# Offset-attention store in 112 and 13 rows, matrix loads in blocks of 32, 32, 32, 16 and 13, and its constants prepared two stages sooner

## The chip, the cores and the metric

The kernel runs on one core of one Trainium2 chip. The metric is the device time of one execution in microseconds. The engines are TensorE (PE, its weight loads PEld), VectorE (DVE), ScalarE (ACT), GpSimd (POOL) and SyncE (SP), which here only issues transfers; each follows its own instruction list and meets the others at semaphores.

## The reference, cut to what matters

A tokenizer, two layers of attention and experts, each added to h. The part that the change is about is the attention of the second layer: each position n of a sequence of 125 looks only at the positions n - o, for 36 offsets o (0 to 32, 48, 64 and 96).

```python
j = pos[None, :] - deltas[:, None]
valid = j >= 0
km = kg * (1.0 + scale_embed)[None, None, :, None, :]       # keys gathered at j
eff_pb = pos_bias + DISP_COS_KERNEL * disp_amp[None, :]
scores = jnp.einsum('bhnd,bhond->bhon', q, km) / math.sqrt(HD) + eff_pb.T[None, :, :, None]
attn = jax.nn.softmax(jnp.where(valid[None, None], scores, -jnp.inf), axis=2)
out = jnp.einsum('bhon,bhond->bhnd', attn, vg) * if_gain[None, :, None, None]
gate = jax.nn.sigmoid(x @ W_gate + b_gate)
return out_flat * gate @ W_out + b_out
```

64 sequences of 125 positions, 128 channels, 8 heads.

## The kernel before, in words

Eight stages run one after the other, each a block of five instruction lists with a barrier behind it: tokenizer, attention, router logits, choose, expert choice, offset attention, dispatch, top1. h stays in SBUF (H) except where the expert choice adds to it in DRAM (h_rows). Every stage has semaphores of its own, and SP clears those of the stage before (clear_old) at the head of its list, ahead of all of its transfers: 19 in attention, 34 in router logits, 15 in choose, 35 in expert choice, 17 in offset attention, 52 in dispatch, 36 in top1.

**Offset attention** (line 1619 on) works on 16 groups of four sequences; in turn g each engine does parts of up to five groups, in an order written out by hand. ACT loads 13 constants at the start (lines 2063 to 2078), DVE splits the biases, scales w_out and fills sum_w and bias (2283 to 2313), POOL masks bias (1835, 1841), and PE, ACT and DVE wait for all that. ACT's list begins with the normalization of groups 0 and 1, and then copies the transposes of group 0 (keep_zT). Then, for a group: PE makes z transposed, queries and keys; DVE and POOL multiply queries by shifted keys (products, 2208 and 1865); PE sums them per head and offset (1939); DVE adds the bias; PE turns the scores so that positions lie on partitions; DVE subtracts the maximum, ACT takes exponentials (2124). The probabilities probs are rows per position n with 36 offsets. The values need them as matrices over (m, n), so SP stores them to DRAM along diagonals (along_diagonals, lines 1802 to 1811: one transfer for the 33 near offsets with 125 rows, each of 33 pieces of 128 B, and one for each of three far offsets), waits until all have landed, and loads the matrices back (as_matrices, 1813 to 1819) in row blocks of 32, 32, 32 and 29; the block that begins at row m has its columns from m on. PE multiplies them with the values two turns after the group's products (values, 1968), then come division, gate and projection. Two buffers p = 0, 1 alternate by group. In PE's list of a turn, the values of group g - 2 come ahead of the queries of group g + 1, for which DVE's and POOL's next products wait. After the last group the list drains: the values of groups 14 and 15 come with no new products beside them.

H comes in at the start in five pieces of groups, each as two transfers of 112 and 13 rows (SPANS).

**Expert choice** (1376 on): for each of 8 experts POOL issues 8 indirect gathers and 8 indirect scatters, PE multiplies, ACT applies Gelu, DVE copies, adds and weighs. **Choose** (1000 on): DVE searches thresholds, POOL makes constants first and numbers one-hot matrices later.

**Top1** (2693 on): 40 tiles of 256 slot rows, four buffers. SP waits for the result of tile i - 4, loads the row number of tile i from SBUF into a register (value_load, 2747), and issues the transfer (2748); PE transposes, multiplies into hidden and out of it; DVE copies the expert's weights, and makes the result.

Of the kernel before, what the change touches and what calls it, by code (L numbers as in the profile page):

```python
# [36 lines left out]
SPARE = EMPTY_TILE + TILE  # L37

# [76 lines left out]
def stage_tokenizer(T):  # L115
# [6 lines left out]
    with ExitStack() as ctx:  # L122
# [54 lines left out]
        def _(sp):  # L177
            T.clear_old(sp)
            for dst, src in ((w_proj[:], t["w_proj"]), (w_pwT[:], t["w_pwT"]), (w_dw[:], t["w_dw"]),
# [4 lines left out]
                sp.dma_start(dst, src).then_inc(weights_in, 16)  # L184

# [142 lines left out]
def stage_attention(T):  # L328
# [15 lines left out]
    with ExitStack() as ctx:  # L344
# [104 lines left out]
        def _(sp):  # L449
            T.clear_old(sp)  # L450
# [382 lines left out]
def stage_router_logits(T):  # L833

    nc, t, sem = T.nc, T.t, T.sem
    with ExitStack() as ctx:
# [34 lines left out]
        def _(sp):  # L871
            T.clear_old(sp)
            sp.dma_start(w_router[:], t["w_router"]).then_inc(weights_in, 16)
# [126 lines left out]
def stage_choose(T):  # L1000
# [17 lines left out]
    NCH = B // PB  # L1018
    STEPS = 16
    with ExitStack() as ctx:  # L1020
# [5 lines left out]

        logit = sb("ch_logit", [128, C])
# [58 lines left out]
        consts = sem("ch_consts")  # L1086
        small = sem("ch_small")
# [36 lines left out]
        def _(sp):  # L1124
            T.clear_old(sp)
            sp.dma_start(logit[:], T.logits.rearrange("e (r c) -> (e r) c", r=R)).then_inc(loaded, 16)
# [11 lines left out]
        def _(pool):  # L1138
# [20 lines left out]

            def number_sequences(c, p):  # L1160
# [7 lines left out]
            with pool.Fori(0, NCH // 2) as k:  # L1168
# [4 lines left out]
        def _(pe):  # L1173
# [33 lines left out]
            with pe.Fori(0, NCH // 2) as k:  # L1207
# [18 lines left out]
        def _(act):  # L1226
# [10 lines left out]
            with act.Fori(0, NCH // 2) as k:  # L1237
# [4 lines left out]
        def _(dve):  # L1242
# [119 lines left out]
            with dve.Fori(0, NCH // 2) as k:  # L1362
# [13 lines left out]
def stage_expert_choice(T):  # L1376
# [11 lines left out]
    with ExitStack() as ctx:  # L1388
# [5 lines left out]

        w1 = [sb(f"ec_w1{p}", [D, F]) for p in range(2)]
# [15 lines left out]

        biases_in = sem("ec_biases_in")
# [19 lines left out]
        def _(sp):  # L1432
            T.clear_old(sp)
# [10 lines left out]
            load(0, 1)  # L1444
            with sp.Fori(1, E // 2) as w:
# [98 lines left out]
        def _(act):  # L1544
            def gelus(w, p, s):
# [20 lines left out]
        def _(dve):  # L1566
# [39 lines left out]

            dve.wait_ge(biases_in, 32)
# [11 lines left out]
def stage_offset_attention(T):  # L1619
# [16 lines left out]
    NO = len(OFFS)  # L1636
# [3 lines left out]
    CHUNK = 16  # L1640
    NCH = (NO + CHUNK - 1) // CHUNK
    LAST = NO - CHUNK * (NCH - 1)

# [3 lines left out]
    PIECES = [(0, 1), (1, 2), (2, 4), (4, 8), (8, NG)]  # L1647
    LAST_OF = [max(u for u in range(NU) if UNITS[u][1] == c) for c in range(NCH)]
# [3 lines left out]
    with ExitStack() as ctx:  # L1652
# [6 lines left out]
        w_qk = sb("oa_w_qk", [D, 2, D])  # L1659
        w_vg = sb("oa_w_vg", [D, 2, D])  # L1660
        w_out = sb("oa_w_out", [D, D])
# [1031 lines left out]
def stage_top1(T):  # L2693
# [11 lines left out]
    with ExitStack() as ctx:  # L2705
# [36 lines left out]
        def _(sp):  # L2742
# [8 lines left out]
            for a in range(4):  # L2751
                load(0, a)
# [210 lines left out]
```

## Time and profile before

| | us |
|---|---|
| median of 3 runs | 1596.55 (1595.9 to 1599.22) |
| profiled execution | 1596.98 |
| its span | 1595.1 |
| offset attention, about | 818 to 1278 |
| top1, about | 1401 to 1595 |

Times in the profile are microseconds from the span's start. Engines without a number at the granted clock run at their own; PEclk is the share of full speed that TensorE was granted. A row of the timeline reads: start, duration, engine, line, operation, output and inputs, count; in brackets the idle time of the engine before it and what ended it. "SPq" is SP's queue of issued transfers: the duration there is the issue, not the transfer.

### The profile page before, as it was taken

The numbers are of one execution on the slowest core, as the hardware profiler recorded it, in microseconds if no ns is written. First come the engines' busy times: TensorE is split into PE (matmuls) and PEld (weight loads), VectorE is DVE, ScalarE is ACT, GpSimd is POOL, SyncE is SP. The second block draws the span as 40 slices with busy tenths as digits, with TensorE's granted clock in tenths as the row PEclk, the third lists the DMA queues.
The fourth block names the chain that finished last, engine by engine and source line by source line (L and its number), as shares of the span: only waits on it lengthen the run. The fifth ranks groups of instructions, "written<-read, shape, count | busy, mean of one in ns | idle before, by whom it ended". The sixth has DMA issues, their size and how long they took to land. (4 is left out here: it accounts for less than half of the span.)

```text
span 1595.1 us, 29637 instructions
## 1 busy us (share of the span) xinstructions
PE 1074.5 (67%) x8217; PEld 710.6 (45%) x8217; DVE 884.7 (55%) x2349; ACT 575.6 (36%) x1629; POOL 1001.7 (63%) x929
## 2 busy tenths in 40 slices
PE   5438988986611117665606799999998555369996
PEld 4415555554111114444502355555455355257875
DVE  4738888886867971111115676676676143224442
ACT  2339888883100222221202333333332044134442
POOL 4948787783300557777747897887895057724454
PEclk9859999997855557888857999999999755579998
DMA  2120000001600104434360444344344242523331
GB/s 65 45 84 26 1 0 0 0 1 48 165 7 0 7 2 101 68 54 65 36 114 13 68 80 83 61 83 84 61 84 85 48 165 83 149 67 88 87 91 37
DMA packets 159872, 96.00 MB, mean 60 GB/s; under 512 B 99577, under 2 KB 152325, under 8 KB 158660
## 3 DMA queue, kind: packets, MB, share of 16 engines
q1 hardware_dynamic: 141077, 73.68, 21.4%
q0 software_dynamic: 16896, 21.23, 6.5%
q8 instruction: 30, 0.49, 0.1%
q10 hardware_dynamic: 1839, 0.36, 0.1%
q14 instruction: 30, 0.25, 0.1%
HBM read 53.95 MB, written 42.22 MB: 60 GB/s over the span
## 5 line engine op out<-in xcount | busy, mean ns | idle before, releaser
L1865 POOL TENSOR_TENSOR oa_prod_pool<-oa_q,oa_k 128x1680 f32<-128x1680 f32 (+7 forms) x128 | 297.3, 2365 | 54.2 <-ACT oa_q L2101 42.1
L510 POOL TENSOR_TENSOR at_probs<-at_probs,at_inv_sum 125x500 f32<-125x500 f32 x128 | 127.8, 1019 | 44.9 <-DVE at_inv_sum L790 44.7
L2764 POOL DMA_INDIRECT out_dram<-tp_result,tp_token x80 | 83.0, 1038 | 110.1 <-DVE tp_result L2873 97.9
L2208 DVE TENSOR_TENSOR oa_prod_dve<-oa_p_q,oa_k 128x1728 f32<-128x1728 f32 (+1 forms) x64 | 127.9, 2003 | 6.9 <-ACT oa_k L2108 6.8
L1968 PE MATMUL oa_p_zk<-oa_dense,oa_v_ones 125*32 125x125 f32 x1024 | 91.7, 529 | 38.9 <-DMA oa_dense<-diagonals 38.4
L1475 POOL DMA_INDIRECT h_rows<-ec_y,ec_rows_out x64 | 100.6, 1572 | 24.3 <-issue 22.9
L1164 POOL TENSOR_TENSOR ch_numbers<-ch_hot_lo,ch_seq_no 125x2048 bf16<-125x2048 bf16 x8 | 42.5, 5314 | 105.5 <-DVE ch_hot_lo L1359 105.5
L2836 ACT ACTIVATE tp_hidden<-tp_p_hidden,tp_now 128x256 f32<-128x256 f32 x160 | 70.5, 473 | 74.3 <-PE tp_p_hidden L2789 74.3
L710 ACT ACTIVATE at_probs<-at_p_s,at_neg_top 125x125 f32<-125x125 f32 x256 | 91.5, 402 | 0.0
L1551 ACT ACTIVATE ec_hidden<-ec_p_hidden,ec_b_now 128x512 f32<-128x512 f32 x64 | 43.6, 687 | 122.9 <-PE ec_p_hidden L1508 122.6
L707 ACT ACTIVATE at_probs<-at_p_s,at_neg_top 125x125 f32<-125x125 f32 x256 | 72.6, 374 | 41.9 <-DVE at_neg_top L779 41.8
L779 DVE TENSOR_REDUCE at_neg_top<-at_p_s 125x4 f32<-125x500 f32 x128 | 79.7, 664 | 11.1 <-PE at_p_s L589 10.9
L589 PE MATMUL at_p_s<-at_k_heads,at_q 64*125 64x500 f32 x256 | 72.5, 641 | 19.6 <-ACT at_probs L710 9.3
L2799 PE MATMUL tp_p_y<-tp_now,tp_hidden 128*128 128x128 f32 x640 | 79.9, 278 | 0.4
L600 PE MATMUL at_p_st<-ident,at_probs 125*125 125x125 f32 x512 | 76.7, 289 | 3.5 <-issue 2.9
L2789 PE MATMUL tp_p_hidden<-tp_xT,tp_now 128*128 128x256 f32 x320 | 77.7, 387 | 1.1 <-ACT tp_xT L2828 0.6
L1968 PEld LDWEIGHTS oa_p_zk<-oa_dense,oa_v_ones 125*32 125x32 f32 x1024 | 42.2, 141 | 79.0 <-DMA oa_dense<-diagonals 31.5
L2799 PEld LDWEIGHTS tp_p_y<-tp_now,tp_hidden 128*128 128x128 f32 x640 | 74.5, 192 | 5.8 <-issue 5.5
L1462 POOL DMA_INDIRECT ec_x<-z_rows,ec_rows_in x64 | 61.5, 961 | 23.3 <-issue 17.1
L2489 POOL DMA_INDIRECT slot_rows<-di_rows,di_slot x64 | 62.2, 972 | 21.1 <-issue 20.8
L1939 PE MATMUL oa_p_sc<-oa_prod_pool,oa_sum_w 128*32 128x372 f32 (+19 forms) x640 | 68.9, 525 | 4.6 <-POOL oa_prod_pool L1865 4.6
L600 PEld LDWEIGHTS at_p_st<-ident,at_probs 125*125 125x125 f32 x512 | 62.5, 190 | 19.5 <-issue 17.9
(352 smaller groups left out, 2653.7 us busy)
## 6 DMA issues: line engine op xcount, KB each, us to landing
tp_rows<-slot_rows SPq DMA_DIRECT2D x40, 258.0 KB, 2.8
diagonals<-oa_probs SPq DMA_DIRECT2D x16, 515.6 KB
oa_dense<-diagonals SPq DMA_DIRECT2D x16, 500.0 KB
oa_dense<-diagonals SPq DMA_DIRECT2D x16, 372.0 KB
experts<-in_m_pack_dram SPq DMA_DIRECT2D x1, 4112.0 KB, 17.1
ec_w<-in_e_w_dram SPq DMA_DIRECT2D x16, 256.0 KB, 3.4
diagonals<-at_zeros SPq DMA_DIRECT2D x2, 1953.1 KB
oa_dense<-diagonals SPq DMA_DIRECT2D x16, 244.0 KB
```

What stands on the lines that cost most here:

```text
L510: pool.tensor_tensor(probs[f][:], probs[f][:], over(inv_sum[:, b, half * HALF:(half + 1) * HALF], L, 2), ALU.mult).then_inc(divided, 1)
L600: last = pe.transpose(p_st[f % 2][:, j, :], probs[f][:, j, :], T.ident[0:L, 0:L])
L707: last = act.activation(probs[f][:, j, :], scores_of(p, f)[:, j, :], ACT.Exp, bias=neg_top[:, b, h:h + 1], scale=-1.0)
L710: last = act.activation(probs[f][:, j, :], scores_of(p, f)[:, j, :], ACT.Exp, bias=neg_top[:, b, h:h + 1], scale=-1.0, accum_out=row_sum[: ...
L779: dve.tensor_reduce(neg_top[:, b, half * HALF:(half + 1) * HALF], scores_of(p, f), AX_X, ALU.min).then_inc(top_done, 1)
L1475: pool.indirect_dma_start(out=T.h_rows, out_offset=bass.IndirectOffsetOnAxis(ap=rows_out[:, s:s + 1], axis=0), in_=y[p][:, s, :], in_offse ...
L1865: last = pool.tensor_tensor(prod_pool[SLOT[u]][:, a:e, :, lo:L], query_window(q_sb[p], e - a, lo), key_window(p, e - a, first, lo), ALU.mult)
L1968: last = pe.matmul(p_zk[32 * q:32 * q + 32, 2 * j + half, :], v_ones[p][:, b, h, :], dense[p][:, :, b * NH + h], start=True, stop=True)
L2208: last = dve.tensor_tensor(prod_dve[SLOT[u]][:, a:e, :, lo:L], query_window(p_q, e - a, lo), key_window(p, e - a, first, lo), ALU.mult)
L2764: pool.indirect_dma_start(out=T.out_rows, out_offset=bass.IndirectOffsetOnAxis(ap=token[a][:, s:s + 1], axis=0), in_=result[a][:, s, :], i ...
L2789: pe.matmul(p_hidden[c][:, 0:TILE], now[a][:, W1 + c * 128:W1 + (c + 1) * 128], xT[p][:], start=True, stop=True).then_inc(hidden_made, 1)
L2799: last = pe.matmul(p_y[p][:, s, :], hidden[p][:, c, s * 128:(s + 1) * 128], now[a][:, W2 + c * D:W2 + (c + 1) * D], start=(c == 0), stop=( ...
```

## The change

Four things. The skewed store of the near offsets becomes two transfers, rows 0 to 112 and 112 to 125 (STORES counts them), and the matrix loads become five (BLOCKS). The 13 constant loads and their preparation by DVE move into the expert choice, and the mask of the bias into the choose stage on POOL; their tiles belong to the tower now, and the offset attention only names them. SP clears old semaphores behind the stage's first transfers. In top1, SP loads the row number before it waits for the result. Also, the moments wait for the shift ahead of bn_stats instead of ahead of bn_aggr, and DVE's memsets of keys and values count into `cleared`.

In the expert choice (the clears move in the same way in every stage):

```diff
         @block.sync
         def _(sp):
-            T.clear_old(sp)
             sp.dma_start(b1[:], t["e_b1"]).then_inc(biases_in, 16)
...
             load(0, 0)
             load(0, 1)
+            T.clear_old(sp)
...
         @block.scalar
         def _(act):
+            for dst, src in ((T.o_w_qk[:], t["o_wqkv"][:, 0:2 * D].rearrange("d (j e) -> d j e", j=2)),
...
+                act.dma_start(dst, src).then_inc(offset_in, 16)
...
+            def clear_offsets():
+                dve.memset(T.o_sum_w[:], 0.0).then_inc(o_zeroed, 1)
+                dve.memset(T.o_bias_rows[:], 0.0).then_inc(o_zeroed, 1)
+                dve.memset(T.o_ones_rows[:], 0.0).then_inc(o_zeroed, 1)
+                dve.wait_ge(o_zeroed, 3)
+                dve.memset(T.o_ones_rows[0:3, :], 1.0).then_inc(o_zeroed, 1)
+
+            def prepare_offsets():
+                dve.wait_ge(offset_in, 16 * 13)
+                dve.tensor_copy(part[0][:], biases[:]).then_inc(o_split, 1)
...
+                dve.tensor_tensor(T.offset_bias[:], T.offset_bias[:], over(bias_col[:], L, 2), ALU.add
+                                  ).then_inc(o_biased, 1)
+
+            clear_offsets()
             dve.wait_ge(biases_in, 32)
             take_weights(0, 0)
             keep_xT(0, 0, 0)
             keep_xT(0, 0, 1)
+            prepare_offsets()
             steps(0, 0)
```

In choose, on POOL behind its own constants:

```diff
+            pool.memset(offset_bias[:], 0.0).then_inc(bias_masked, 1)
+            pool.wait_ge(bias_masked, 1)
+            for c in range(NCH - 1):
+                pool.affine_select(out=offset_bias[:, c, :], in_=offset_bias[:, c, :], compare_op=ALU.is_ge, fill=-1e30,
```

In the offset attention:

```diff
+    BLOCKS = ((0, 32), (32, 64), (64, 96), (96, 112), (112, L))
+    STORES = len(SPANS) + NO - NLOC
+    LOADS = len(BLOCKS)
...
-                sp.dma_start(bass.AP(d.tensor, (PAD - OFF_LOCAL) * row, [[row + col, L], [row, NLOC], [1, BH]]),
-                             probs[p][:, 0:NLOC].rearrange("n o b h -> n o (b h)")).then_inc(skewed[p], 16)
+                for lo, hi in SPANS:
+                    sp.dma_start(bass.AP(d.tensor, (PAD - OFF_LOCAL) * row + lo * (row + col),
+                                         [[row + col, hi - lo], [row, NLOC], [1, BH]]),
+                                 probs[p][lo:hi, 0:NLOC].rearrange("n o b h -> n o (b h)")).then_inc(skewed[p], 16)
...
-                for m in range(0, L, 32):
-                    e = min(m + 32, L)
+                for m, e in BLOCKS:
                     sp.dma_start(dense[p][m:e, m:L, :], T.diagonals[p][PAD + m:PAD + e, m:L]).then_inc(dense_in[p], 16)
...
-            pe.wait_ge(weights_in, 16 * 13)
-            pe.wait_ge(scaled, 7)
-            pe.wait_ge(split, 8)
...
-            act.wait_ge(weights_in, 16 * 13)
-            act.wait_ge(cleared, 2)
+            act.wait_ge(cleared, 3)
...
                 dve.memset(k_sb[i][:, 0:PAD], 0.0)
-                dve.memset(v_ones[i][:], 1.0)
-            dve.memset(sum_w[:], 0.0)
-            dve.memset(bias[:], 0.0).then_inc(bias_steps, 1)
...
+                dve.memset(v_ones[i][:], 1.0).then_inc(cleared, 1)
```

In top1:

```diff
         def _(sp):
-            T.clear_old(sp)
 
             def load(w, a):
                 i = 4 * w + a
                 row = sp.value_load(T.tile_row[0:1, bass.ds(i, 1)], min_val=0, max_val=EMPTY_TILE)
+                if at_least(w, 1):
+                    sp.wait_ge(result_done, i - 3)
                 sp.dma_start(rows[a][:], T.slot_rows[bass.ds(row, TILE), :].rearrange("(s n) c -> n s c", n=128)
                              ).then_inc(rows_in[a], 16)
 
             for a in range(4):
                 load(0, a)
+            T.clear_old(sp)
             with sp.Fori(1, NTILES // 4) as w:
                 for a in range(4):
-                    sp.wait_ge(result_done, 4 * w + a - 3)
                     load(w, a)
```

## Rows read from the trace of the kernel before

**Rows 1.** Busy time in stretches: length, PE, PEld, DVE, ACT, POOL, PEclk, DMA share, GB/s.

```profile
818.00:1278.00 460.00, 381.21 (x3076) 203.11 (x3076) 282.14 (x539) 126.26 (x289) 330.38 (x199) 0.92 0.42 74
...
1071.00:1094.10 23.10, 23.10 (x192) 12.35 (x192) 16.74 (x33) 7.55 (x19) 20.12 (x13) 1.00 0.46 78
```

**Rows 2.** Timeline, the start of the offset attention.

```profile
823.74 0.81 DVE L2194 BATCH_NORM_STATS2 oa_stats<-H 125x6 f32<-125x128 f32 x4
824.96 0.38 ACTq L2077 DMA_DIRECT2D oa_biases<-in_o_bqk_dram  x1
826.64 0.20 POOL L1854 TENSOR_TENSOR oa_shift_by<-oa_neg_mean,oa_rstd 125x4 f32<-125x4 f32 x1
836.11 1.65 ACT L2087 ACTIVATE oa_z<-H,oa_shift_by,oa_rstd 125x128 f32<-125x128 f32 x4 [54.40 <-DMA oa_biases<-in_o_bqk_dram]
841.97 0.55 DVE L2313 TENSOR_TENSOR oa_bias<-oa_bias,oa_bias_col 128x375 f32<-128x375 f32 x1
847.06 0.55 ACT L2095 COPY oa_zT<-oa_p_zk 128x500 f32<-128x500 f32 x1
850.58 18.37 POOL L1865 TENSOR_TENSOR oa_prod_pool<-oa_q,oa_k 128x1680 f32<-128x1680 f32 x8 [1.74 <-ACT oa_k L2108]
```

**Rows 3.** The page's costliest groups, the values matmuls; then single ones from the timeline.

```profile
L1968 PE MATMUL oa_p_zk<-oa_dense,oa_v_ones 125*32 125x125 f32 x1024 | 91.7, 529 | 38.9 <-DMA oa_dense<-diagonals 38.4
...
1096.23 2.87 PE L1968 MATMUL oa_p_zk<-oa_dense,oa_v_ones 125*32 125x125 f32 x32 [2.10 <-DMA oa_dense<-diagonals]
...
1240.02 2.87 PE L1968 MATMUL oa_p_zk<-oa_dense,oa_v_ones 125*32 125x125 f32 x32 [7.12 <-DMA oa_dense<-diagonals]
...
1261.87 2.89 PE L1968 MATMUL oa_p_zk<-oa_dense,oa_v_ones 125*32 125x125 f32 x32 [13.12 <-DMA oa_dense<-diagonals]
```

**Rows 4.** Timeline of SP: issues of one group's store and loads, and the last store.

```profile
1071.75 0.27 SPq L1806 DMA_DIRECT2D diagonals<-oa_probs  x1
...
1084.53 1.55 SPq L1819 DMA_DIRECT2D oa_dense<-diagonals  x4
...
1234.84 0.27 SPq L1806 DMA_DIRECT2D diagonals<-oa_probs  x1
```

**Rows 5.** GB/s in 40 slices of 95:125 (zero fill), 1071:1085 (store), 1084:1098 (load), 523:531 (choose).

```profile
GB/s 115 104 133 117 125 117 117 120 117 120 115 123 104 120 120 120 117 117 117 112 120 120 117 115 120 115 117 117 120 117 117 115 115 117 120 112 142 112 115 117
...
GB/s 0 0 0 0 29 68 68 68 65 59 54 54 52 54 54 54 53 54 53 54 53 54 52 54 53 54 54 54 52 55 54 53 45 46 10 8 0 0 0 0
...
GB/s 0 0 0 0 594 137 0 640 91 0 272 272 68 476 0 67 290 156 201 11 21 21 21 21 32 21 32 21 32 21 21 32 0 14 68 68 68 65 63 52
...
GB/s 0 0 0 0 0 12 62 54 47 49 53 53 48 48 44 51 54 51 55 58 61 59 56 58 57 46 29 20 11 5 8 28 32 27 27 16 0 0 0 0
```

**Rows 6.** Waits in top1 (us in total, times, longest), and the chain through SP.

```profile
PE tp_p_xT L2779 <- DMA tp_rows<-slot_rows: 40.5, 17, 31.4
...
1478.68 0.36 DVE tp_result L2873
1479.14 0.27 SPq L2747
...
1479.85 2.78 DMA tp_rows<-slot_rows
```

**Rows 7.** Timeline, the starts of attention and of dispatch.

```profile
94.61 0.20 POOL L482 TENSOR_TENSOR at_var_eps<-at_mv,eps 125x4 f32<-125x4 f32 x1 [7.33 <-DMA at_b_agg<-in_b_agg_dram]
...
1278.22 0.16 DVE L2593 MEMSET di_ones_row<- 1x125 f32 x1 [0.37 <-PEq L1652]
...
1281.38 0.36 SPq L2435 DMA_DIRECT2D di_w_gate<-in_r_w_dram  x1
```

**Rows 8.** Timeline, the first expert of the expert choice on DVE and POOL.

```profile
620.15 0.30 DVE L1575 COPY ec_weight<-ec_x 128x8 f32<-128x8 f32 x1 [7.27 <-DMA ec_x<-z_rows,ec_rows_in]
...
624.99 0.69 DVE L1597 TENSOR_TENSOR ec_y<-ec_plus_b,ec_weight 128x512 f32<-128x512 f32 x1
...
630.46 1.64 POOL L1475 DMA_INDIRECT h_rows<-ec_y,ec_rows_out  x1 [1.05 <-issue]
```

More of the change, by code:

```diff
@@ L37 @@
 SPARE = EMPTY_TILE + TILE
+NO = len(OFFS)
+CHUNK = 16
+NCH = (NO + CHUNK - 1) // CHUNK
+LAST = NO - CHUNK * (NCH - 1)
 class Tower:
@@ L1017, in stage_choose @@
     PB = 8
-    NCH = B // PB
+    CHUNKS = B // PB
     STEPS = 16
@@ L1158, in _ @@
             pool.wait_ge(consts, 10)
+            pool.memset(offset_bias[:], 0.0).then_inc(bias_masked, 1)
+            pool.wait_ge(bias_masked, 1)
+            for c in range(NCH - 1):
+                pool.affine_select(out=offset_bias[:, c, :], in_=offset_bias[:, c, :], compare_op=ALU.is_ge, fill=-1e30,
+                                   base=NH * (CHUNK * c - OFF_LOCAL), pattern=[[NH, L]],
+                                   channel_multiplier=1).then_inc(bias_masked, 1)
+            for i in range(1, LAST):
+                rows, far = slice(32 * i, 32 * i + 32), OFFS[CHUNK * (NCH - 1) + i]
+                pool.wait_ge(bias_masked, NCH - 1 + i)
+                pool.affine_select(out=offset_bias[rows, NCH - 1, :], in_=offset_bias[rows, NCH - 1, :],
+                                   compare_op=ALU.is_ge, fill=-1e30, base=-far, pattern=[[1, L]],
+                                   channel_multiplier=0).then_inc(bias_masked, 1)
+            pool.wait_ge(bias_masked, NCH + LAST - 1)
             def number_sequences(c, p):
@@ L1166, in number_sequences @@
                                    ALU.mult).then_inc(seq_numbered, 1)
-            with pool.Fori(0, NCH // 2) as k:
+            with pool.Fori(0, CHUNKS // 2) as k:
                 for p in range(2):
@@ L1206, in _ @@
                 sums(zeros[:, 0:HI], zeros[:], e, start=True, stop=False)
-            with pe.Fori(0, NCH // 2) as k:
+            with pe.Fori(0, CHUNKS // 2) as k:
                 for p in range(2):
@@ L1393, in ps @@
             return ctx.enter_context(nc.psum_tensor(name, shape, dt))
+        T.o_w_qk = T.sb("o_w_qk", [D, 2, D])
+        T.o_w_vg = T.sb("o_w_vg", [D, 2, D])
+        T.o_w_out = T.sb("o_w_out", [D, D])
+        T.o_b_qk = T.sb("o_b_qk", [D, 2])
+        T.o_bias_rows = T.sb("o_bias_rows", [128, 4, D], BF16)
+        T.o_ones_rows = T.sb("o_ones_rows", [128, GT], BF16)
+        T.o_sum_w = T.sb("o_sum_w", [D, NO, 4 * NH])
+        w_out = sb("ec_w_out", [D, D])
+        gain = sb("ec_gain", [D, 1])
+        biases = sb("ec_biases", [3, 4, D])
+        rest = sb("ec_rest", [3, 4, D])
+        part = [sb(f"ec_part{i}", [3, 4, D], BF16) for i in range(2)]
+        bias_acc = sb("ec_bias_acc", [3, 4, D])
+        shift = sb("ec_shift", [D, NO])
+        pos_bias = sb("ec_pos_bias", [128, NCH])
+        cosines = sb("ec_cosines", [128, NCH])
+        amp = sb("ec_amp", [128, 1])
+        bias_col = sb("ec_bias_col", [128, NCH])
         w1 = [sb(f"ec_w1{p}", [D, F]) for p in range(2)]
```

173 lines of the change are left out of this document (67 added, 106 removed).

## The prediction

> **What bounds the kernel now.** I read the stage table first (busy time of each engine between the barriers), then the page's group of the values matmuls, the timeline of TensorE, SP and ACT in the offset attention, the transfer rates of short stretches, and last the waits and the chain of the final stage. The profiled execution took 1596.98 us (span 1595.1 and 1.9 around it), 0.03% above the median of the runs, 1596.55, so I subtract from 1597.0 and read the result as a median; about 0.2% (3.2 us) is what a measurement can tell from no change.
>
> The offset attention (818 to 1278) is the longest stage, with TensorE busy 381 of 460 us. In one turn of its loop (a group of four sequences) TensorE is busy 23.10 of 23.10 us at the full granted clock (1.00, the 2.4 GHz level) [rows 1]. So a turn cannot be shorter than about 23.1 us; the time above that is waits, and they have three places. At the start, ACT's first normalization begins at 836.11 although its statistics were taken at 823.74: it waited for the last constant to land, and products start only at 850.58 [rows 2]. In the loop and the drain, the values matmuls (line 1968) wait 38.4 us for the matrices that go out to DRAM along diagonals and come back [rows 3]. In the last stage TensorE waits 40.5 us for slot rows, 31.4 of it the first, so 9.1 us inside the loop, in 16 waits [rows 6].
>
> **Start of the offset attention.** The change moves 13 constant loads, the masks and the DVE preparation out. What is left in front of the first product is one chain. DVE has only its memsets of keys and values left (they end near 821.1). The first rows of H are issued 1.05 us sooner; before they were in by 823.74 [rows 2], so the first statistics start between 821.1 and 823.7. I take 822.5. Statistics and aggregates take 1.2 us (0.81 and 0.38 with a gap), the four small Pool steps 1.9 with their wait, normalization 1.65 [rows 2]: 827.3. ACT does the second group's normalization before it copies the first transposes; that one waits for the second Pool round (1.7, after 827.3) and takes 1.65, so the copy that was at 847.06 comes at 830.7. From that copy to the first Pool product it was 850.58 - 847.06 = 3.5 us [rows 2]: 834.2. The Pool memset of the first matrix buffer (3.43 us) ends near 832.5 and hides. Gain 850.6 - 834.2 = 16.4; bounds 15.2 (rows of H no sooner than before) and 17.8. I take **16**. The other H pieces are only issued sooner.
>
> **Store and matrix loads.** One group: the store is issued at 1071.75, the loads at 1084.53 (12.8 us later, when all stores had landed), TensorE starts on them at 1096.23: 11.7 us [rows 3, 4]. Together 24.5. TensorE itself arrives 22.4 us after the issue (1096.23 less its wait of 2.10), so it waits 2.10 [rows 3]. The next turn starts late by that and so has hardly a wait: long and short turns alternate.
>
> How wide are these transfers? The zero fill of 125-row pieces runs at about 117 GB/s; the end of the matrix load, which is the 29-row block, runs at 21 to 32, on average 23, for 14 slices of 0.35 us = 4.9 us [rows 5]. 117 is five times 23. The readings fit 125 rows on five engines, 29 rows on one, and 32-row blocks on all 16. Then the store puts 4125 pieces of 128 B, 825 on each of five engines, through at 54 GB/s [rows 5], that is 11.9 ns a piece and engine. With 112 rows on 16 engines (231 pieces each), 13 rows on 13 (33 each) and the three far offsets still on five (75 in all), the busiest has 339 pieces instead of 900: 4.0 us instead of 10.7, with the same 2.1 us around: 6.1 instead of 12.8. Is one engine as fast when 16 work? The choose stage's store of 8000 pieces of 32 B in 112 and 13 rows ran at some 53 GB/s [rows 5], 9.7 ns a piece and engine, so generation and engines bear it. The load loses its tail of 4.9 us and gets about 0.3 back: 7.1. Issue of one store and one load more costs some 0.7 us on SP, behind transfers. Sum 6.1 + 7.1 + 0.2 = 13.4 us for 24.5. Bounds: store 5 to 10, load 6.5 to 9; 11.5 to 19.
>
> All of that range is under 22.4, so the waits of the loop go wholly. They are 38.4 less the last two, which belong to the drain (7.12 and 13.12): **18.1** [rows 3]. What is late next is TensorE's own order (23.1); Pool is busy 20.1 and DVE 16.7 of the 23.1 [rows 1], so neither takes over. Bounds 14 and 18.2.
>
> **Drain.** The last group's store is issued at 1234.84 and its values start at 1261.87: 27.0 us, more than 24.5 because it runs beside the tail of the load before it [rows 3, 4]. With 13.4 it would be 1248.3. TensorE would arrive at 1241.6 (1261.87 - 13.12 - the 7.12 before it), so the transfer still decides: **13.6** more. Bounds 8 and 15.5.
>
> **Constants two stages sooner.** In the expert choice, ACT issues the 13 loads from about 597.4 for some 6.8 us, long before its first activation has its data. DVE gets the memsets (2.2 us, while it waits for rows) and the preparation, 842.5 - 836.1 = 6.4 us [rows 2], between 612.9 and 620.15, where it had 7.27 us idle [rows 8]. It needs the constants by 613.7. They landed 10.8 us after the last issue beside the 4 MB load of H, which here would be 615.0: 1.3 us late [rows 2]. Behind DVE and TensorE stands Pool, which bounds the stage with back-to-back indirect transfers; its first scatter starts at 630.46, 4.8 us after DVE has its data ready (625.68) [rows 8]. That covers the 1.3. I cost it at **0**; bounds -0.5 (less traffic) and +5 (landing twice as late). The masks add about 2.1 us to Pool in the choose stage, ahead of 87 us idle: 0.
>
> **Clears moved behind the first transfers.** SP clears 52 semaphores at the start of dispatch and its first DMA is at 1281.38, against 1278.22 for DVE [rows 7]: some 62 ns each. Attention (19 clears): Pool waits 7.33 us for the last small weight and starts at 94.61 [rows 7], so **1.2** us comes off. Last stage (36): the first transposes wait for the first slot rows (the 31.4) [rows 6], so **2.2**. Choose: 0.2 (DVE waits only 0.24 us for its logits). Router, expert choice, dispatch: another engine is later there, 0. Bounds for all 2 and 4; I take **3.6**.
>
> **Last stage, register load ahead of the wait.** Now a result ends at 1479.04, SP then loads the row number (0.27, from 1479.14), works out the address, and the transfer starts at 1479.85: 0.81 us [rows 6]. The load moved ahead takes 0.4 to 0.7 of these off. The 16 waits total 9.1, mean 0.57, one in about every second tile. I take **9**; bounds 4 and 9.1. Next is TensorE itself.
>
> **Sum.** 16 + 18.1 + 13.6 + 0 + 3.6 + 9 = 60.3. 1597.0 - 60.3 = 1536.7, rounded **1537 us**.
>
> **A rule that speaks against it.** The rows show 117 and 54 GB/s for 125-row transfers against five times 23 [rows 5], which leaves 11 engines free. The Trainium skill, page "DMA: Bandwidth & Descriptors", section "Rules for kernel authors", says of two transfers to disjoint partition halves "Don't bother", as both spread over all engines anyway and serialize. By the rows the store and the load gain 11 us a group; by that rule nothing, and the time is that of the first rival. The trace speaks against the rule for these shapes, since the rates are no full spread.
>
> **Rivals.** (1) The split spreads nothing: the change doesn't do what it says. The waits of [rows 3] stay; left are 16 + 3.6 + 9 = 28.6: **1568 us**. For: small pieces run slowly everywhere; against: the factor of five. (2) The last stage keeps its waits, because SP's address work, not the load of the number, is what is late, or another buffer is: 9 less: **1546**. For: of 0.81 us only 0.27 is plainly the load; against: the mean wait is 0.57 and partial relief shortens each. (3) Constants land late in the expert choice and DVE holds TensorE and then Pool: 5 us less: **1542**. For: 10.8 us after issue; against: 4.8 us of slack on Pool. (4) **Slower**: 16 engines that write 128 B pieces into DRAM get in each other's way, and the store takes longer than 12.8 us. A turn waits on average half of what store plus load exceed 22.4, and the drain the whole. With s the store, the latency L is s + 7.3. Compared with now, 14 turns cost 7 x (L - 22.4) - 18.1 more, the drain L - 27, and 28.6 is gained elsewhere: zero at L = 28.8, s = 21.5. At s = 25 it is some **1625 us**. For: no row shows 128 B stores on 16 engines; against: 32 B pieces at 9.7 ns.
>
> **How the numbers follow.** Forecast 0.72, (1) 0.08, (2) 0.12, (3) 0.05, (4) 0.03. The bounds of the terms added would reach from 1529 to 1558, and not all fall on one side. I take 1526 to 1558, which holds the forecast, (2) and (3) and leaves out (1) and (4). Faster 0.97, same 0.01, slower 0.02: even (1) is 1.8% below, and only (4) beyond its point is slower.
>
> **What would show it.** First product at about 16 us after the stage's start (now 32); store to load about 6 us and load to values about 7; no wait for the matrices in the loop, values every 23.1 us, one wait of some 6 us in the drain; in the expert choice DVE's preparation before 621 with Pool without a gap; in the last stage under 1 us of waits for rows after the first. Wrong would be: values that still wait, a store longer than 10 us, a turn above 23.5, or Pool idle in the expert choice.

## The result

The changed kernel takes 1541.11 us (median; 1538.46 to 1541.79), the kernel before 1597.62 in the same comparison: ratio 0.9643, 95% interval 0.9627 to 0.966. I had forecast 1537 us, with 1526 to 1558 as the range. The profiled execution has a span of 1539.5 us, 55.6 less than before.

| part of the span | before | after | gained | my term |
|---|---|---|---|---|
| up to the expert choice (clears) | 597.4 | 596.2 | 1.3 | 1.4 |
| expert choice | 221.1 | 224.0 | -2.9 | 0 |
| offset attention, start to first Pool product | 32.0 | 16.2 | 15.9 | 16 |
| first product to values of group 13 | 364.4 | 348.0 | 16.4 | 18.1 |
| values of group 13 to the stage's end | 63.2 | 51.8 | 11.4 | 13.6 |
| dispatch | 124.4 | 124.5 | -0.1 | 0 |
| last stage, start to first transposes (clears) | 4.6 | 2.5 | 2.0 | 2.2 |
| last stage, first transposes to its end | 188.0 | 176.4 | 11.6 | 9 |

### The profile page after: what moved, and what is told of

It is laid out like the page before. It is cut to its first block and busy times, and to the rows that moved or that the text cites. A ratio compares the mean times of both kernels' runs of the same rounds, so it can differ in the third digit from the quotient of the medians.

```text
span 1539.5 us, 29668 instructions
## 1 busy us (share of the span) xinstructions
PE 1073.8 (70%) x8217; PEld 713.4 (46%) x8217; DVE 883.4 (57%) x2348; ACT 575.2 (37%) x1629; POOL 1005.8 (65%) x930
## 5 line engine op out<-in xcount | busy, mean ns | idle before, releaser
L2035 PE MATMUL oa_p_zk<-oa_dense,oa_v_ones 125*32 125x125 f32 x1024 | 91.6, 527 | 10.5 <-DMA oa_dense<-diagonals 9.0
L786 DVE TENSOR_REDUCE at_neg_top<-at_p_s 125x4 f32<-125x500 f32 x128 | 79.6, 664 | 10.8 <-PE at_p_s L596 10.8
L1509 POOL DMA_INDIRECT ec_x<-z_rows,ec_rows_in x64 | 62.5, 977 | 23.2 <-issue 16.8
L2006 PE MATMUL oa_p_sc<-oa_prod_pool,o_sum_w 128*32 128x372 f32 (+19 forms) x640 | 70.1, 534 | 4.1 <-POOL oa_prod_pool L1936 4.1
L607 PEld LDWEIGHTS at_p_st<-ident,at_probs 125*125 125x125 f32 x512 | 63.2, 192 | 19.4 <-issue 16.9
L451 DVE COPY at_probsT<-at_p_st 125x500 f32<-125x500 f32 x96 | 61.8, 672 | 17.1 <-PE at_p_st L607 14.0
```

What stands on the lines that cost most here:

```text
L607: last = pe.transpose(p_st[f % 2][:, j, :], probs[f][:, j, :], T.ident[0:L, 0:L])
L786: dve.tensor_reduce(neg_top[:, b, half * HALF:(half + 1) * HALF], scores_of(p, f), AX_X, ALU.min).then_inc(top_done, 1)
L2035: last = pe.matmul(p_zk[32 * q:32 * q + 32, 2 * j + half, :], v_ones[p][:, b, h, :], dense[p][:, :, b * NH + h], start=True, stop=True)
```

## The profile after

The page's group of the values matmuls, then single ones in the timeline (the answer to [rows 3]):

```profile
L2035 PE MATMUL oa_p_zk<-oa_dense,oa_v_ones 125*32 125x125 f32 x1024 | 91.6, 527 | 10.5 <-DMA oa_dense<-diagonals 9.0
...
1000.37 2.86 PE L2035 MATMUL oa_p_zk<-oa_dense,oa_v_ones 125*32 125x125 f32 x32 [0.15 <-ACT oa_k L2160]
...
1219.92 2.86 PE L2035 MATMUL oa_p_zk<-oa_dense,oa_v_ones 125*32 125x125 f32 x32 [8.97 <-DMA oa_dense<-diagonals]
```

Of 38.4 us of waits for the matrices one is left, 9.0 us, that of the last group. In the loop TensorE waits 0.15 us, for ACT. One turn in the stage table (as [rows 1]), 23.20 us with TensorE busy 23.11 of them:

```profile
1000.40:1023.60 23.20, 23.11 (x192) 12.38 (x192) 16.85 (x33) 7.64 (x19) 20.22 (x13) 1.00 0.41 78
```

The timeline of SP (as [rows 4]), a group in the loop and the last one:

```profile
977.89 3.91 SPq L1888 DMA_DIRECT2D diagonals<-oa_probs  x2
981.84 1.44 SPq L1892 DMA_DIRECT2D diagonals<-oa_probs  x3
984.88 2.13 SPq L1901 DMA_DIRECT2D oa_dense<-diagonals  x5
...
1204.28 3.91 SPq L1888 DMA_DIRECT2D diagonals<-oa_probs  x2
1208.24 1.43 SPq L1892 DMA_DIRECT2D diagonals<-oa_probs  x3
1211.26 2.13 SPq L1901 DMA_DIRECT2D oa_dense<-diagonals  x5
```

Store to loads is now 7.0 us (984.88 - 977.89; it was 12.8), loads to values 8.7 (1219.92 - 1211.26; 11.7), together 15.6. The GB/s of the stretch 1204 to 1221 in 40 slices (as [rows 5]): the near store runs at 118 to 186 where it ran at 54, and falls to 62 to 77 at its end, where the far offsets go out; the load has no tail at 21 to 32.

```profile
GB/s 0 0 19 186 135 118 126 137 162 160 75 77 62 65 62 10 0 0 0 301 301 38 527 38 168 280 168 280 92 221 220 115 127 23 0 0 0 0 0 0
```

The start of the offset attention in the timeline (as [rows 2]): statistics at 823.05, normalization 3.2 us later instead of 12.4, products 16.2 us after the stage's first instruction (820.18).

```profile
823.05 0.87 DVE L2243 BATCH_NORM_STATS2 oa_stats<-H 125x6 f32<-125x128 f32 x4 [0.39 <-DMA H<-h_rows]
...
826.25 1.65 ACT L2139 ACTIVATE oa_z<-H,oa_shift_by,oa_rstd 125x128 f32<-125x128 f32 x4 [42.88 <-POOL oa_shift_by L1925]
...
831.30 0.55 ACT L2147 COPY oa_zT<-oa_p_zk 128x500 f32<-128x500 f32 x1
...
836.35 3.77 POOL L1936 TENSOR_TENSOR oa_prod_pool<-oa_q,oa_k 128x1680 f32<-128x1680 f32 x1 [3.27 <-ACT oa_k L2160]
```

Between the last two of these lines TensorE makes queries and keys. Its matmuls for the queries, first in the trace before and then in the trace after:

```profile
847.89 1.00 PE L1907 MATMUL oa_p_q<-oa_zT,oa_w_qk 128*128 128x500 f32 x2
...
832.30 1.87 PE L1974 MATMUL oa_p_q<-oa_zT,o_w_qk 128*128 128x500 f32 x2
```

They are the same two matmuls. From the copy of the transposes to the first product the granted clock was 1.00 before and 0.63 after, and this stretch grew from 3.5 to 5.05 us.

Waits in the last stage (as [rows 6]): 0.8 us after the first wait, instead of 9.1.

```profile
PE tp_p_xT L2794 <- DMA tp_rows<-slot_rows: 30.2, 3, 29.4
```

What did not go as forecast is the expert choice. DVE's preparation runs from 611.56 to 618.02, ahead of its next rows at 619.48, so the constants came in time. But Pool, which bounds the stage, has slow transfers that it hadn't before: a gather of 1.38 us for 0.94 beside the preparation, and from then on about one scatter per expert of 1.8 to 2.0 for 1.55. Timeline of Pool and DVE, the first such place and one of the later ones:

```profile
612.40 0.67 DVE L1682 TENSOR_TENSOR ec_rest<-ec_biases,ec_part 3x512 f32<-3x512 f32 x1
612.52 1.38 POOL L1509 DMA_INDIRECT ec_x<-z_rows,ec_rows_in  x1 [0.30 <-issue]
...
691.58 0.69 DVE L1659 TENSOR_TENSOR ec_y<-ec_plus_b,ec_weight 128x512 f32<-128x512 f32 x1
691.86 1.83 POOL L1522 DMA_INDIRECT h_rows<-ec_y,ec_rows_out  x1 [0.31 <-issue]
```

The same step in the trace before, where the scatter starts 1.23 us after the multiplication, not 0.28:

```profile
690.38 0.69 DVE L1597 TENSOR_TENSOR ec_y<-ec_plus_b,ec_weight 128x512 f32<-128x512 f32 x1
...
691.61 1.55 POOL L1475 DMA_INDIRECT h_rows<-ec_y,ec_rows_out  x1 [0.30 <-issue]
```

## The experiments

My theory from the prediction: a transfer is as wide as its rows divide over the engines, a turn waits only for what store plus load exceed 22.4 us, and the other terms add up beside it. Ratios are to the kernel before, with 95% intervals. The medians come from five sets of runs, in which the kernel before itself took 1593.6 to 1597.9 us, so rows are compared by their ratios and stages and not by their medians. The last three columns are read from one profile of each kernel (us).

| kernel | median | ratio | expert choice | offset attention | last stage from first transposes |
|---|---|---|---|---|---|
| before | | 1 | 221.1 | 459.7 | 188.0 |
| changed | 1541.1 | 0.9643 (0.9627 to 0.966) | 224.0 | 416.0 | 176.4 |
| loads_in_four | 1543.9 | 0.9671 (0.9651 to 0.969) | 224.0 | 417.9 | 176.2 |
| store_in_one | 1544.6 | 0.968 (0.9662 to 0.9697) | 224.1 | 420.8 | 176.4 |
| both_back | 1561.3 | 0.9786 (0.977 to 0.9803) | 224.0 | 439.2 | 175.7 |
| store_64_61 | 1724.4 | 1.0809 (1.0786 to 1.0832) | 224.2 | 599.9 | |
| constants_alone | 1581.2 | 0.9919 (0.9905 to 0.9933) | 224.2 | 442.3 | 187.4 |
| number_after_wait | 1549.8 | 0.9726 (0.9713 to 0.9739) | 223.4 | 415.7 | 187.2 |
| clears_first | 1545.2 | 0.9688 (0.9675 to 0.9701) | 223.7 | 415.0 | 176.1 |
| prepared_last | 1537.2 | 0.9646 (0.9633 to 0.9659) | 224.5 | 413.4 | 176.4 |
| loaded_and_prepared_last | 1537.1 | 0.9634 (0.9619 to 0.9648) | 224.2 | 414.4 | 175.8 |
| sum_in_psum | 1537.8 | 0.9626 (0.9613 to 0.9639) | 221.4 | 413.6 | 178.0 |
| sum_in_psum_before | 1594.7 | 0.9981 (0.9966 to 0.9995) | 220.8 | 456.5 | 188.0 |
| psum_and_prepared_last | 1538.7 | 0.9626 (0.9612 to 0.9639) | 221.4 | 413.2 | 177.5 |

**The load's width alone** (loads_in_four).

```diff
-    BLOCKS = ((0, 32), (32, 64), (64, 96), (96, 112), (112, L))
+    BLOCKS = ((0, 32), (32, 64), (64, 96), (96, L))
```

> The changed kernel with the matrix loads in the old blocks (32, 32, 32 and 29 rows); the store stays in 112 and 13. My theory: a group's way out and back may last 22.4 us before a turn waits for it; it lasts 15.6 now and would last about 18.6 (load 8.7 back to 11.7), so no wait returns in the loop and only the drain pays, 3 us (up to 4.9, the old tail): 1544 us, 1544 to 1546. Rival, each part removes its own share of the waits, whatever the other does: the load is 3.0 of the 8.9 us saved per group, a third of the 27.8 us gained in loop and drain, so 9 us: 1550 us, with waits for the matrices in the loop.

The last group's values wait longer, and its load takes 11.1 us (1225.01 less the issue at 1213.90). Its page's group and that wait:

```profile
L2035 PE MATMUL oa_p_zk<-oa_dense,oa_v_ones 125*32 125x125 f32 x1024 | 91.7, 528 | 12.9 <-DMA oa_dense<-diagonals 11.3
...
1225.01 2.89 PE L2035 MATMUL oa_p_zk<-oa_dense,oa_v_ones 125*32 125x125 f32 x32 [9.62 <-DMA oa_dense<-diagonals]
```

11.3 us in two waits, both in the drain (1.7 and 9.6), none in the loop. The stage takes 1.9 us more than after, nearer to my 3 than to the rival's 9. The seven profiles with the changed store and loads give 413.2 to 416.0 us for the stage, so the 1.9 by itself would say little; what places it is the transfer's 11.1 us and the waits.

**The store's width alone** (store_in_one): `for lo, hi in ((0, L),)` around the near store.

> The changed kernel with the store of the near offsets in one transfer of 125 rows; the loads stay in 32, 32, 32, 16 and 13. My theory: store 12.8 us instead of 6.9, so 12.8 + 8.7 = 21.5 us out and back, still 0.9 below the 22.4 from which a turn waits. So the loop keeps (nearly) all of its gain and the drain pays 5.9: 1547 us; if some turns fall short of the margin up to 1553. Rival, shares that add up: two thirds of 27.8, 18.5 us: 1560 us. A second rival, that one transfer is as wide as two: 1541 us and 7 us from store to load.

Store to loads is 12.7 us again (909.24 to 921.90). The waits of the values are 14.4 us:

```profile
L2036 PE MATMUL oa_p_zk<-oa_dense,oa_v_ones 125*32 125x125 f32 x1024 | 91.7, 528 | 16.0 <-DMA oa_dense<-diagonals 14.4
```

All but 0.2 of it lie in the drain (4.3 and 9.9). 21.0 us out and back (last group, 1205.30 to 1226.30) is below 22.4, and the loop keeps its pace. The stage costs 4.8 us, and the whole kernel 0.0037 of the time before, 5.9 us; not 18.5.

**Both back** (both_back): the two edits together.

> The changed kernel with store and loads both as before (one transfer of 125 rows; blocks of 32, 32, 32 and 29); constants, clears and the register load stay changed. My theory: 24.5 us out and back, 2.1 above 22.4: the waits return in every second turn (16.4 us in the loop) and the drain pays 11.4: 1569 us (the prediction's first rival had 1568 for this). The sum of the two single reversals under my theory is only 9 us; if shares add up, it is the sum of the two single losses here, too.

```profile
L2036 PE MATMUL oa_p_zk<-oa_dense,oa_v_ones 125*32 125x125 f32 x1024 | 91.7, 528 | 33.8 <-DMA oa_dense<-diagonals 33.8
```

Now each of the sixteen turns has its wait, mostly of about 1 us in the loop; before, thirteen had one. Each part alone had cost 1.9 and 4.8 us of the stage; both cost 23.2. So either part alone would have cleared the loop, and the shares do not add up. Out and back took 24.5 us in the last group (1222.13 to 1246.63), as I had worked out for before. Of the 27.8 us expected, 4.0 are missing in the drain: before, it had taken 63.2 us from the values of group 13 to the end, here 59.3, with the same transfers. The trace before has its last store start 18.9 us after the one ahead of it, here 21.0. The drain's length hangs on how the turns fall, too: it is 59.3 to 63.2 us in the four profiles with the old transfers (61.0 on average) and 49.5 to 51.8 in the seven with the new ones (50.5). Before and after are the longest of their kind, and some 10.5 us are what the width gives on average.

**Two transfers, cut elsewhere** (store_64_61): `((0, 64), (64, L))` for the near store.

> The changed kernel with the store in two transfers of 64 and 61 rows instead of 112 and 13. My theory: what counts is over how many engines the rows of a transfer divide. 64 go onto 16, 61 (a prime) onto one: 61 x 33 = 2013 pieces at 9.7 to 11.9 ns are 19.5 to 24 us, with 2.1 around 21.6 to 26 from store to load, and with the load of 8.7 that is 30 to 35 us, 8 to 12 above the 22.4. A turn waits half of that on average: 14 turns 55 to 86, the drain 15 to 19, so 1611 to 1646 us, slower than the kernel before. Rival, two transfers go through faster than one, in whatever rows they are cut: 1541 us. Second rival, the rule quoted in the prediction (disjoint halves gain nothing over one transfer, as each is spread anyway): like the store in one transfer, some 1547 us. The busy shares of the stretch between store and load show it: one engine of 16 is a busy share of 0.06.

8% slower than before. Timeline of SP, one turn, and GB/s in 40 slices of 1030 to 1066:

```profile
1030.95 4.53 SPq L1889 DMA_DIRECT2D diagonals<-oa_probs  x2
1035.52 24.25 SPq L1893 DMA_DIRECT2D diagonals<-oa_probs  x3
1062.03 2.13 SPq L1902 DMA_DIRECT2D oa_dense<-diagonals  x5
...
GB/s 284 181 198 149 203 155 181 68 11 11 11 11 11 11 11 11 11 11 11 11 11 11 11 11 11 11 11 11 11 11 11 11 22 42 5 0 178 284 199 212
```

Up to about 1034.8 the row shows the load of the group before, in pieces of 1.6 to 16 kB; the first piece of 128 B starts at 1034.79. The 64 rows are through within some 2 us, at 120 to 150 GB/s, and then the 61 rows go at 11, 128 B in 11.6 ns. The DMA engines' busy share there is 0.10, where I had expected 0.06 for one engine of 16; but the store of 125 rows has 0.51 at 54 GB/s in the trace before, again five times as much. That is the width by rows, at its extreme, and neither rival: two pieces are 5.8 us faster than one (12.8 to 7.0) or 18.3 slower (12.8 to 31.1), by where they are cut. The Trainium skill, page "DMA: Bandwidth & Descriptors", section "Rules for kernel authors", says "Don't bother" of two transfers to disjoint partition halves. For these shapes the measurement decides against it. The Trainium skill, page "DMA: Bandwidth & Descriptors", section "Why a DMA increments its semaphore by 16 and not by 1", takes as the number of engines the largest up to 16 that divides the slowest dimension of both sides, which makes 1 of 61 and 29 rows and 5 of 125. All of these rows agree with it. My price was too low (1611 to 1646 us): store to loads took 31.1 us, and since SP issues the next store only behind these loads, the turn itself became 33.3 us (1095.28 - 1062.03), not half of an excess.

**Constants alone on the kernel before** (constants_alone): of the diff the parts in choose and expert choice and the constants' part of the offset attention, clears, store, loads and the last stage as before.

> The kernel before with one part of the change alone: constant loads, masks and preparation moved to the expert choice and the choose stage. Store, loads, clears and the register load are as before. My theory: 15.9 us less from the start of the offset attention to its first product, and 2.9 us more in the expert choice (224.0 instead of 221.1, as in every profile with the moved preparation so far), so 13 us gained: 1584 us. As the waits of loop and drain depend on how turns and transfers fall, up to 4 us on either side. If the 2.9 us come from clears or another part, the expert choice takes 221 us here and 16 us are gained: 1581 us. Rival, the start is bound by something else that came with other parts (the rows of H issued sooner): 14.7 us or less from stage to product gained.

A ratio of 0.9919 is 12.9 us, my 13. The expert choice takes 224.2 us: its loss comes with the constants. From the stage's start to the first product it is 17.65 us (839.75 - 822.10), so 14.4 gained. That is the number of my rival for this term, and it is right for most of the missing 1.5: 1.1 belong to the rows of H, which the clears hold up (the first statistics come 4.0 us after the stage's start, in the changed kernel 2.9), and 0.3 to the matmuls of the keys, which take 1.88 us instead of 1.53 (granted clock from copy to product 0.50, in the changed kernel 0.63).

**The register load back** (number_after_wait): the diff of the last stage undone, its clears kept.

> The changed kernel with the register load of the last stage back behind the wait. My theory: SP's 0.8 us between result and issue comes back in the steps of the last stage: from its first transposes to its end 188 us instead of 176.4, so 11.6 us more, 1552.7 us, with waits for slot rows after the first of some 9 us in 16 places. Rival, part of the 11.6 us is owed to the clears or to the layout of the code: then only the 9 us of the waits come back, 1550 us, or less.

```profile
PE tp_p_xT L2793 <- DMA tp_rows<-slot_rows: 40.6, 18, 28.8
```

11.8 us in 17 waits after the first, against 0.8: 11.0 us more of waits, and the stage is 10.8 longer. By the ratios the kernel loses 0.0083, some 13 us; its median of 1549.8 looks like the rival's 1550 only because the kernel before took 1593.6 in the same set. So this term is the register load's alone.

**The clears back** (clears_first): T.clear_old(sp) first in each stage.

> The changed kernel with SP's clears of old semaphores back at the head of its list in every stage. My theory: attention starts its work 1.2 us later, choose 0.2, the last stage 2.0 to 2.2 and the offset attention up to 1.1 (the rows of H bound its start now): 4.5 us more, 1545.6 us; the expert choice takes 224 us as in the changed kernel. Rival, clears are hidden nearly everywhere: under 2 us, 1543 us at most.

Attention's first weight is issued at 86.71 instead of 85.70, the first product comes 18.0 us after the offset attention's start instead of 16.2, and in the last stage the first transposes 5.0 after DVE's first copy instead of 2.5. That is 1.0 + 1.8 + 2.4 = 5.2, for 4.5 expected; the ratios, 0.9688 against 0.9643, make it some 7 us, with intervals of about 2 on either side of each. Not hidden.

**Where the 2.9 us come from.** First the preparation put at the end (prepared_last): clear_offsets() and prepare_offsets() behind DVE's last weigh.

> The changed kernel with DVE's memsets and preparation of the constants behind its last step of the expert choice instead of in its first expert; the 13 loads stay at the start. My theory: the expert choice takes 2.9 us longer than before because DVE's preparation slows indirect transfers of Pool that start beside it (1.0 us by the end of the preparation), and the shift makes one scatter of each later expert start beside DVE's multiplication of y (five times 0.25 to 0.4 us). Without it the stage takes 221.1 to 221.5 up to its last expert; the last eight scatters may meet the preparation there and lose up to 1.5. So 221 to 222.6 us and a total of 1538.3 to 1540 us. Rival, the loads of the constants (more packets on the same engines) or the layout of the code are the cause: 224 us in the stage, and 1541 us.

This theory fell. The gathers beside which the preparation had run are back at 0.95 us, but the stage takes 224.5. The slow scatters come all the same; the first one in the timeline:

```profile
632.64 0.69 DVE L1659 TENSOR_TENSOR ec_y<-ec_plus_b,ec_weight 128x512 f32<-128x512 f32 x1
...
632.79 1.98 POOL L1522 DMA_INDIRECT h_rows<-ec_y,ec_rows_out  x1 [0.30 <-issue]
```

In the trace before, DVE's multiplication starts 35.01 us after the stage's first copy and this scatter 34.98; here it is 34.88 and 35.03. A tenth of a microsecond decides. By its ratio, 0.9646, this kernel is as fast as the changed one, as the rival had it. So I moved the operand instead of the preparation (sum_in_psum):

```diff
-        plus_b2 = sb("ec_plus_b2", [128, HT, D])
+        plus_b2 = ps("ec_plus_b2", [128, HT, D])
```

Two more kernels go with it: the kernel before with this edit alone (sum_in_psum_before), and the changed kernel with this edit and the preparation last (psum_and_prepared_last). The three expectations in this order:

> The changed kernel with one tile of the expert choice (plus_b2, the sum that DVE multiplies by the weight) in PSUM instead of SBUF. The moved preparation stays in the first expert. The theory that the preparation costs its 2.9 us by itself fell: with it at the end the stage took 224.5 us. New theory: in every trace the slow indirect transfers of the later experts start 0.1 to 0.4 us after DVE's multiplication with two operands from SBUF; a transfer that starts 0.25 us after DVE's addition, which reads PSUM, takes its usual time. So only the multiplication from SBUF holds Pool up, and a tenth of a microsecond of shift decides whether a transfer starts beside it; the order of the loop then repeats it in each expert. With the sum in PSUM the five to eight slow transfers of the later experts go (2.4 us), and the stage takes 221.4 to 221.8 us; total 1538.6 us. Rival 1, DVE's operations of that length slow Pool wherever their operands lie: 224 us. Rival 2, something else comes once per expert (code, the weights' loads): 224 us, with the slow transfers in the same places though the multiplication reads PSUM.

> The kernel before with plus_b2 in PSUM and nothing else. Theory of the phase: before, only one transfer (2.06 us instead of 1.55) met the multiplication, so at most 0.5 us is to be had: the expert choice takes 220.6 us for 221.1, the total is the same within 0.1%. Rival, the multiplication from PSUM is simply quicker, or every transfer pays for the multiplication: 2 us or more gained here, as much as in the changed kernel.

> The changed kernel with plus_b2 in PSUM and the preparation behind DVE's last step of the expert choice. Theory: the slow transfers of the later experts are gone, and the preparation moves its own hits from the first expert (1.0 us) to the last eight scatters (0.8 us): 221.2 to 221.5 us in the stage, 1538.4 us in all, no different from the version with the sum in PSUM alone. If hits early in the stage cost more than their own time (PE and DVE wait for gathers that come later), this one is a microsecond faster than that version.

```profile
663.73 0.69 DVE L1659 TENSOR_TENSOR ec_y<-ec_plus_b,ec_weight 128x512 f32<-128x512 f32 x1
663.86 1.55 POOL L1522 DMA_INDIRECT h_rows<-ec_y,ec_rows_out  x1 [0.30 <-issue]
```

In sum_in_psum a scatter that starts 0.13 us after the multiplication takes its usual time, and the stage 221.4 us, as expected; on the kernel before 220.8, as expected too, though its whole ratio of 0.9981 is 0.19% below the kernel before, and I had allowed 0.1%. The stage itself gives only 0.3 us of that; the profile's offset attention took 3.2 us less, in which the edit does nothing. With the preparation last as well there is no further gain. These two versions of the changed kernel have the smallest ratio, 0.9626, but its interval overlaps that of the changed kernel; what is shown is 2.6 us less in the stage. With the sum in PSUM on both sides the moved preparation costs 0.6 us (221.4 against 220.8), of which 0.5 lie in two gathers that start beside it.

Last, what tips it: the loads put behind ACT's first two experts as well, with the sum back in SBUF (loaded_and_prepared_last).

> The changed kernel with the preparation behind DVE's last step of the expert choice and the 13 loads behind ACT's first two experts; the sum stays in SBUF. What is open is what shifts DVE against Pool by a tenth of a microsecond in the first expert. If it is the loads' packets beside the first gathers, the first expert falls as before the change, its scatter starts just ahead of the multiplication, and the slow scatters stay away until something shifts them: 221.1 us plus 0.8 for the preparation beside the last scatters, 222 us in the stage, 1536 to 1538 us in all. If it is not the loads (the order of the code, or chance from one build to the next), the slow scatters come as in every other changed kernel: 224 to 224.5 us.

224.2 us: it is not the loads. The first slow scatter stands at the same place:

```profile
630.90 2.05 POOL L1522 DMA_INDIRECT h_rows<-ec_y,ec_rows_out  x1 [0.30 <-issue]
```

It starts 0.07 us behind the multiplication; in the trace before the same scatter starts 0.03 ahead of it, and takes 1.56. Everything else of the first expert agrees within 0.1 us. So the kernel before stood a tenth of a microsecond from the same loss, and a shift smaller than I could have worked out from any row decides. What makes that shift is open. So is whether the kernel before is on the good side in every execution: I have one profile of it.

## Why the prediction was right, and where it was not

**Start of the offset attention, 16: 15.9.** The order of the chain was right, but that the number fits is in part luck. Counted from the stage's start (818.55 in the forecast, 820.18 after), the first statistics came at 2.9 us where I had 3.95. From there to the copy of the transposes it took 8.25 us, for 8.2 forecast. From that copy to the first product it took 5.05 us, and I had taken over the 3.5 of before: this step failed. The matmuls for queries and keys took 1.87 and 1.53 us instead of 1.00 each, as the granted clock was 0.63 in this stretch and not 1.00. Before, TensorE had been at work from 841.96 on with breaks of under 1 us; after, it had been idle for 2.81 us just ahead. All twelve kernels with the moved constants take 4.9 to 5.4 us here at a granted clock of 0.50 to 0.67; both with the constants in the old place take 3.5 at 1.00. So 1.1 us gained by earlier statistics hid most of the 1.5 lost to the clock. Alone the constants gave 14.4; the clears ahead of the rows of H, which I had put at 1.2, gave 1.1.

**Width of store and load.** The reading of [rows 5] (125 rows on five engines, 29 on one) carried the forecast, and store_64_61 shows it. Two sizes were off, both inside their bounds. The store took 7.0, not 6.1: I had hidden the issue of the far offsets behind the near store, and it comes after it (3.91 + 1.43 us of issue on SP, then 1.6 until the loads). The load took 8.7, not 7.1: it lost its tail (11.7 to 8.7) but not the 4.9 us that I had read off the tail's slices, as the rows of that tail still have to go: from its first packet to its last it was 9.8 us before and is 6.7 now. The 8.7 is the longest of the seven profiles with the new transfers; the others have 7.8 to 8.2 for the last group.

**Loop, 18.1: 16.4.** No wait for the matrices is left in the loop, and a turn is 23.1 to 23.3 us. The term was mis-sized by counting waits: the first one, 5.06 us, became 3.9 us of time (first product to first values 54.1 to 50.2 us), as TensorE now arrived 1.1 us later there, and from the first values to those of group 13 it was 12.5 instead of 13.0. Up to that arrival the mean granted clock was 0.83 instead of 0.86; that this makes the 1.1 us is not shown.

**Drain, 13.6: 11.4.** 15.6 us out and back instead of 13.4 is the 2.2 that are missing. Of the 27.0 us that I took from before, 24.5 are the transfers' (both_back shows them in the same place); the rest was the fall of its turns.

**Constants, 0: a loss of 2.9.** This step failed, too, and nothing hid it. I weighed when the constants would land and how much slack Pool had behind DVE; both held. What I had not priced is that Pool's own instructions get longer, by where they start beside DVE's. It was inside my bound of +5, but for another reason. Most of the 2.9 us is not the preparation's own price: with it and its loads moved to the end the loss stays, and with the sum in PSUM all but 0.3 of it goes while the preparation stays. In the trace after, seven transfers that start beside DVE's multiplication are 2.35 us longer in all and two gathers beside the preparation 0.54; before, one transfer was 0.50 longer. That is 2.4 of the 2.9, most of it the price of an alignment that the change tipped; where the other 0.5 lies is open.

**Clears, 3.6: 3.3**, and clears_first gives 5.2 with the 1.8 that I had counted under the start. That 1.3 of the 3.3, up to the expert choice, agrees with my 1.4 shows little: in the ten profiles with the same code up to there the expert choice begins at 595.6 to 598.6. Attention itself shows it better: Pool's wait for the last small weight ends 8.0 us after DVE's first instruction of the stage before and 6.8 after, 1.2 as forecast.

**Last stage, 9: 11.6.** The mechanism was right: after the change TensorE waits 0.8 us. The size was not: I took the waits of one profile, 9.1. Profiles with the old order show 9.1, 9.6, 10.8 and 11.8. In the profile before, the waits for rows account for 8.3 of the 11.6 (9.1 less 0.8); the other 3.3 are not in them, and I have not traced them. TensorE's busy time in the stage, with the same matmuls, is 4.2 us less after (158.8 for 163.0).

The errors partly cancel: -2.9, -2.2, -1.7 and -0.3 against +2.6 leave -4.5; with the 0.1 of start and of dispatch that is 60.3 less the 55.6 us of the spans. The bounds of my terms add up to 1532 to 1559 us, not to the 1529 to 1558 that I wrote; the measured time lies inside either. Of the rivals, (1) is out by the store's 7.0 us, (2) by the waits of 0.8, (4) by the same store; (3) gave a loss near what came, with a cause (late constants) that did not occur.

## What to carry to other kernels

Read a slow transfer's GB/s beside that of a stretch with a known number of engines: a factor of five, or of ten and more, names the row count that divides badly, and one cut at another row mends it. Where two transfers follow each other and a turn has a fixed time to spare, price them together against that time: here either edit would have cleared the loop, and the second was worth only the drain. When work moves onto an idle engine beside an engine that bounds the stage, price what its instructions do to the other's, and not just its time and arrival; and where two engines' instructions hold each other up by the moment at which they start, expect that a shift of a tenth of a microsecond can cost a few (here 2.4). When a chain is shortened, a duration taken over from before holds only at the granted clock that it was read at: read the clock beside it.

## What the runs showed of the hardware that I had not expected

A Pool indirect transfer is longer when it starts just behind the start of a DVE multiplication of two SBUF operands. In ten of the eleven traces with the sum in SBUF (after and the nine experiments without PSUM) 64 transfers of the expert choice started 0.1 to 0.4 us after that multiplication, and every one took 0.18 to 0.47 us more than usual (1.55 for a scatter, 0.95 for a gather). The earlier the start, the larger the loss: start and loss add up to 0.55 to 0.61 us after the multiplication's start in all 64, as if the transfer were held until then; the multiplication takes 0.69. Nine others that started 0.06 to 0.5 after it fit the same sum (0.55 to 0.58); one of them, 0.06 after it and 0.50 longer, is the only one in the eleventh trace, before. The 16 that started 0.5 to 0.8 after it were at most 0.05 longer, and the 15 that started between 0.2 ahead of it and 0.03 behind at most 0.01. With the sum in PSUM eight transfers started 0.1 to 0.4 after it, and none was over 0.04 longer. The loop then keeps its order, so one unlucky start repeats itself in each expert.

The Trainium skill, page "SBUF — State Buffer", section "Who interferes with whom", says that a DVE instruction with two SBUF inputs contends with a Pool instruction that reads SBUF, and that one with at most one such input, outside the two-port modes, doesn't. The runs agree, 64 of 64 on one side and 8 of 8 on the other, where the indirect transfer has its row list in SBUF. I did not weigh that rule before the prediction.
